# Queries stored slice by slice, mix weights loaded in quarters, the residual added in SBUF: one transformer block on eight cores

**Profiler page.** One profiled execution on the slowest core, in us unless ns is written; L12 is line 12 of the kernel. 1 busy time (PEld: TensorE's weight loads), 2 busy tenths in 40 slices (PEclk: granted clock), 3 DMA queues, 4 the chain that ended last, 5 costly groups with the idle time before them and its releaser, 6 DMA issues.

```text
span 1247.6 us, 22035 instructions; the slowest of 8 cores (1219.4 to 1247.6 us)
## 1 busy us (share of the span) xinstructions
PE 1017.1 (82%) x7146; PEld 676.4 (54%) x7214; DVE 877.7 (70%) x821; ACT 881.6 (71%) x1121; POOL 73.3 (6%) x92
## 2 busy tenths in 40 slices
PE   3897788988987988988778888865467776999997
PEld 1353455555555656666546666644356554844443
DVE  5321477555578887788967776785569989878863
ACT  2555677777678988888869888876578894555531
POOL 2002000000000000000000100100000000110110
PEclk9899999999999999999989999998788897999999
DMA  8924248611156468368986897799853424644443
GB/s 274 322 35 68 33 83 148 125 46 46 46 109 135 97 71 116 64 124 115 149 94 69 103 139 99 78 111 160 151 88 75 114 50 124 122 77 99 66 61 62
DMA packets 96896, 129.31 MB, mean 104 GB/s; under 512 B 63664, under 2 KB 82752, under 8 KB 95824
## 3 DMA queue, kind: packets, MB, share of 16 engines
q1 hardware_dynamic: 87344, 81.41, 33.3%
q0 software_dynamic: 9440, 46.46, 25.8%
HBM read 81.63 MB, written 60.92 MB: 114 GB/s over the span
## 4 chain that ended last, share of the span: by engine, by line
PE 50%; ACT 16%; DMA 11%; issue 10%; DVE 10%; SPq 1%; ACTq 0%; DVEq 0%
PE ps L339 12%; ACT eg L659 11%; PE ps L476 10%; PE ps L332 9%; PE ps L414 8%; PE ps L432 8%; DMA qsl<-qd 8%; DMA stage<-wq 2%; DVE eg L998 2%; DVE d L981 2%; DVE d L986 2%; ACT cxo L678 1%; ACT kT L547 1%; PE ps L330 1%; ACT vN L550 1%
## 5 line engine op out<-in xcount | busy, mean ns | idle before, releaser
L659 ACT ACTIVATE eg<-ps 128x912 bf16<-128x912 f32 x576 | 514.6, 931 | 54.7 <-PE ps L414 47.2
L414 PE MATMUL ps<-qsl,kT 128*128 128x228 bf16 x2304 | 326.1, 267 | 124.7 <-ACT eg L659 73.5
L432 PE MATMUL ps<-eg,vN 128*128 128x228 bf16 x2304 | 314.5, 268 | 9.7 <-DVE cxo L1007 5.1
L414 PEld LDWEIGHTS ps<-qsl,kT 128*128 128x128 bf16 x2304 | 203.3, 99 | 219.6 <-issue 186.4
L998 DVE TENSOR_TENSOR eg<-eg,rr 128x3648 bf16<-128x3648 bf16 x144 | 295.4, 2052 | 11.4 <-ACT rr L670 11.3
L981 DVE TENSOR_TENSOR d<-eg 128x1824 bf16<-128x1824 bf16 x144 | 159.1, 1105 | 146.3 <-ACT eg L659 145.9
L432 PEld LDWEIGHTS ps<-eg,vN 128*128 128x128 bf16 x2304 | 230.2, 100 | 20.5 <-issue 11.1
L332 PE MATMUL ps<-wv,xnT 128*128 128x512 bf16 x502 | 122.9, 385 | 19.3 <-ACT eg L659 14.0
L339 PE MATMUL ps<-xnT,wk 128*128 128x512 bf16 x486 | 113.8, 388 | 24.9 <-ACT eg L659 15.3
L339 PEld LDWEIGHTS ps<-xnT,wk 128*128 128x128 bf16 x512 | 49.0, 99 | 83.4 <-issue 31.2
L664 ACT ACTIVATE den<-den 128x912 f32<-128x912 f32 x72 | 69.9, 971 | 27.0 <-DVE den L991 26.7
(11 more groups left out here) (108 smaller groups left out, 742.2 us busy)
## 6 DMA issues: line engine op xcount, KB each, us to landing
out<-cxo POOLq DMA_DIRECT2D x27, 912.0 KB, 9.3
qsl<-qd SPq DMA_DIRECT2D x34, 456.0 KB, 8.1
xt<-x SPq DMA_DIRECT2D x24, 512.0 KB, 5.9
out<-cxo SPq DMA_DIRECT2D x9, 912.0 KB, 9.6
out<-xres POOLq DMA_DIRECT2D x9, 912.0 KB, 23.3
x<-out SPq DMA_DIRECT2D x9, 912.0 KB, 9.9
out<-go POOLq DMA_DIRECT2D x12, 456.0 KB, 7.5
xs<-x SPq DMA_DIRECT2D x8, 512.0 KB, 13.2
```

Of the source, the lines that this page charges most:

```text
L414: r = e.matmul(ps[:, o:o + W], kT[blk % 2][:, g * 1024 + kk * 128:g * 1024 + kk * 128 + 128], qsl[:, (s % 2) * GW + g * W:(s % 2) * GW + ( ...
L432: r = e.matmul(ps[:, o:o + W], vN[blk % 2][:, kk * D + g * 128:kk * D + g * 128 + 128], src[:, (m % 2) * GW + g * W:(m % 2) * GW + (g + 1) ...
L659: e.activation(eg[(n // 2) % RING][:, o:o + 4 * W], psap((u % 2) * 1024, [[512, 2], [1, 2 * W]]), AF.Exp, scale=1.0 / 32.0).then_inc(s_dr, 1)
```

**Timings so far.**

| | before |
|---|---|
| time, median of three runs (us) | 1256.72 |
| profiled execution, its own time (us) | 1249.16 |
| its span on the slowest core, and on all eight (us) | 1247.6; 1219.4 to 1247.6 |
| TensorE / VectorE / ScalarE busy, share of the span | 82% / 70% / 71% |
| packets of DMA, and those under 512 bytes | 96,896; 63,664 |
| issue to landing of `wkTs<-wfd` and `wrTs<-wfd`, 2048 KB each (us) | 63.5 and 61.8 |
| issue to landing of `qsl<-qd`, 34 of 456 KB, median (us) | 8.1 |
| issue to landing of `out<-xres`, 9 of 912 KB, median (us) | 23.3 |
| issue to landing of `x<-out`, 9 of 912 KB, median (us) | 9.9 |

**Task.**

```python
x = hidden_states                                   # (4, 4096, 1024) f32
h = layernorm(x)
q, k, v = h @ Wq + bq, h @ Wk + bk, h @ Wv + bv     # 8 heads of 128
s = einsum("bngh,bmgh->bnmg", q, k) / 32
x = x + einsum("bnmg,bmgh->bngh", softmax(s, axis=-1), v)   # over the heads g
n = layernorm(x)
n_prev = n shifted by one row
xr = mu_r * n + (1 - mu_r) * n_prev
xk = mu_k * n + (1 - mu_k) * n_prev
x = x + sigmoid(xr @ W_r.T) * (square(relu(xk @ W_k.T)) @ W_v.T)
```

**Change tried.** Four things change. The queries lie in `qd` slice by slice, so that a core's partition reads one run of 3,648 bytes a slice and not 8 of 456; each pair of heads is stored with three transfers. The mix weights `wkT` and `wrT` are loaded in four quarters each, at iterations 180 to 192 and 208 to 220, and not whole at 224. The attention adds up in a buffer `ctxd` of its own; `x1` is loaded from `xres`, and `ctxd` is added to it in SBUF by an accumulating transfer. The mix of chunks 1 to 4 is added to `x1` on VectorE and stored; that of chunk 0, whose `x1` is stored to `out` first, is added in memory as before. The diff, cut to its core:

```diff
-N_LOAD, N_SQUARE, N_TREE, N_SUMS, N_VAR, N_ROOT = 238, 242, (243, 245), 250, 251, 254
+N_LOAD, N_SQUARE, N_TREE, N_SUMS, N_VAR, N_ROOT = 230, 242, (243, 245), 250, 251, 254
+N_STORE = 246
 N_CENTRE, N_NORM, N_DIFF, N_MIXK, N_LOAD1 = 255, 259, 263, (267, 271), 266
-N_SQUARE1, N_TREE1 = 277, (281, 285)
+N_SQUARE1, N_TREE1 = 280, (282, 286)
+
+N_WK, N_WR = (180, 184, 188, 192), (208, 212, 216, 220)
...
-    qd = nc.dram_tensor("qd", [128, NH * NQ], BF16)
+    qd = nc.dram_tensor("qd", [128, NSL * GW], BF16)
+    ctxd = nc.dram_tensor("ctxd", [128, NSL * GW], F32)
...
-    x1 = at("x1", 8 * CW, F32, XNT0)
+    x1 = [at("x1_%d" % c, 8 * CW, F32, o) for c, o in enumerate((XNT0, XNT0, EG0 + 32 * CW, EG0 + 64 * CW, XNT0))]
...
         def square_x1(c):
-            e.wait_ge(d_x1, loaded[c])
+            e.wait_ge(d_x1[c % 2], loaded[c])
             if c:
                 e.wait_ge(s_mu, c)
             view = [[CW, 8], [1, width[c]]]
-            e.activation(ap(xsq, 0, view), ap(x1, 0, view), AF.Square).then_inc(s_xq, 1)
+            e.activation(ap(xsq, 0, view), ap(x1[c], 0, view), AF.Square).then_inc(s_xq, 1)
...
-            if c:
-                e.wait_ge(d_oa[d // 2], 16 * c)
+            if c == 1:
+                e.wait_ge(d_o0[d // 2], 16)
+            elif c:
+                e.wait_ge(d_oa[d // 2], 16 * (c - 1))
...
-        def add_last(d):
-            c, part = NCH - 1, ap(go[d // 2], (d % 2) * W, [[2 * W, 2], [1, W]])
+        def add_x1(c, d):
+            part = ap(go[d // 2], (d % 2) * W, [[2 * W, 2], [1, W]])
             e.wait_ge(s_tm, 8 * c + d + 1)
-            e.tensor_tensor(part, part, ap(x1, d * CW, [[W, 2], [1, W]]), op=OP.add).then_inc(s_fin, 1)
+            e.tensor_tensor(part, part, ap(x1[c], d * CW, [[W, 2], [1, W]]), op=OP.add).then_inc(s_fin, 1)
...
-                    if c == NCH - 1:
-                        add_last(d)
+                    if c:
+                        add_x1(c, d)
...
-            if s >= F0:
-                e.wait_ge(d_in, 16 * (s - F0 + 1))
-            e.dma_start(out_h.ap()[:, sl * GW:(sl + 1) * GW], cxo[:], accum_op=OP.add).then_inc(d_ca, 16)
-
-        def add_rows(f):
-            if f:
-                e.wait_ge(d_in, 16 * f)
-            e.dma_start(out_h.ap()[:, f * GW:(f + 1) * GW], xres_h.ap()[:, f * GW:(f + 1) * GW],
-                        accum_op=OP.add).then_inc(d_in, 16)
-
-        def add_out(c, k):
-            sl = slices[c]
-            e.wait_ge(s_tm, 8 * c + 2 * k + 2)
-            e.dma_start(bass.AP(out_h, sl[0] * GW + 2 * k * W, [[NSL * GW, 128], [GW, len(sl)], [1, 2 * W]]),
-                        ap(go[k], 0, [[2 * W, len(sl)], [1, 2 * W]]), accum_op=OP.add).then_inc(d_oa[k], 16)
+            e.dma_start(ctxd.ap()[:, sl * GW:(sl + 1) * GW], cxo[:], accum_op=OP.add).then_inc(d_ca, 16)
+
+        def add_rest(c):
+            e.wait_ge(d_xr[c % 2], loaded[c])
+            e.wait_ge(d_ca, 16 * (F0 - NSL + slices[c][-1] + 1))
+            for k, sl in enumerate(slices[c]):
+                e.dma_start(ap(x1[c], k * W, [[CW, 8], [1, W]]), bass.AP(ctxd, sl * GW, [[NSL * GW, 128], [W, 8], [1, W]]),
+                            accum_op=OP.add).then_inc(d_x1[c % 2], 16)
+
+        def add_out(k):
+            e.wait_ge(s_tm, 2 * k + 2)
+            e.wait_ge(d_o1, 16)
+            e.dma_start(out_h.ap()[:, 2 * k * W:2 * k * W + 2 * W], go[k][:, 0:2 * W],
+                        accum_op=OP.add).then_inc(d_o0[k], 16)
...
-            if 2 * NSL < s <= 3 * NSL:
-                add_rows(s - 2 * NSL - 1)
-        for c in range(NCH - 1):
-            for k in range(4):
-                add_out(c, k)
-        e.wait_ge(d_ca, 16 * (SEGS - NSL))
+            if s == F0 + 1:
+                add_rest(0)
+            if s == F0 + 5:
+                add_rest(1)
+        add_rest(2)
         for k in range(4):
-            e.wait_ge(d_oa[k], 16 * (NCH - 1))
+            add_out(k)
+        add_rest(3)
+        add_rest(4)
+        for k in range(4):
+            e.wait_ge(d_o0[k], 16)
...
-        def store_q(c, i):
-            if i % 2 == 0:
-                e.wait_ge(s_qh, 4 * c + i // 2 + 1)
-            else:
-                e.wait_ge(s_dr, use["Q", c, i // 2] + 1)
-            src = qse[i] if c < 2 else qst[8 * (c - 2) + i]
-            e.dma_start(bass.AP(qd, i * NQ + c * 512, [[NH * NQ, 128], [1, 512]]),
-                        src[:]).then_inc(d_qe[i] if c < 2 else d_qt[c - 2], 16)
+        def store_q(c, p):
+            e.wait_ge(s_dr, use["Q", c, p] + 1)
+            src, o = (qse, 2 * p * 512) if c < 2 else (qst, (8 * (c - 2) + 2 * p) * 512)
+            for sl in range(512 * c // W, (512 * c + 511) // W + 1):
+                lo, hi = max(sl * W, 512 * c), min(sl * W + W, 512 * c + 512)
+                e.dma_start(bass.AP(qd, sl * GW + 2 * p * W + lo - sl * W, [[NSL * GW, 128], [W, 2], [1, hi - lo]]),
+                            ap(src, o + lo - 512 * c, [[512, 2], [1, hi - lo]])
+                            ).then_inc(d_qe[p] if c < 2 else d_qt[c - 2], 16)
...
-            e.dma_start(qsl[:, (s % 2) * GW:(s % 2) * GW + GW], bass.AP(qd, sl * W, [[NH * NQ, 128], [NQ, 8], [1, W]])
-                        ).then_inc(d_ql[s % 2], 16)
+            e.dma_start(qsl[:, (s % 2) * GW:(s % 2) * GW + GW], qd.ap()[:, sl * GW:(sl + 1) * GW]).then_inc(d_ql[s % 2], 16)
...
-            e.dma_start(out_h.ap()[:, s * GW:(s + 1) * GW], cxo[:]).then_inc(d_cx, 16)
-
-        def load_x1(c):
+            e.dma_start(ctxd.ap()[:, s * GW:(s + 1) * GW], cxo[:]).then_inc(d_cx, 16)
+
+        def load_rest(c):
             if c == 0:
                 e.wait_ge(s_fill, last_of_chunk[7] + 1)
                 e.wait_ge(s_xn, 33)
+            elif c == 1:
+                e.wait_ge(s_xc, 1)
+                e.wait_ge(d_o1, 16)
+            elif c < 4:
+                e.wait_ge(s_cx, 2 * NIT)
             else:
-                e.wait_ge(s_xc, c)
-            e.wait_ge(d_ca, 16 * (F0 - NSL + slices[c][-1] + 1))
+                e.wait_ge(s_fin, 8)
             for k, sl in enumerate(slices[c]):
-                e.dma_start(ap(x1, k * W, [[CW, 8], [1, W]]), bass.AP(out_h, sl * GW, [[NSL * GW, 128], [W, 8], [1, W]])
-                            ).then_inc(d_x1, 16)
+                e.dma_start(ap(x1[c], k * W, [[CW, 8], [1, W]]), bass.AP(xres_h, sl * GW, [[NSL * GW, 128], [W, 8], [1, W]])
+                            ).then_inc(d_xr[c % 2], 16)
+
+        def store_first():
+            e.wait_ge(d_x1[0], loaded[0])
+            e.dma_start(bass.AP(out_h, 0, [[NSL * GW, 128], [W, 8], [1, W]]),
+                        ap(x1[0], 0, [[CW, 8], [1, W]])).then_inc(d_o1, 16)
+
+        def store_out(c, k):
+            sl = slices[c]
+            e.wait_ge(s_fin, 8 * (c - 1) + 2 * k + 2)
+            e.dma_start(bass.AP(out_h, sl[0] * GW + 2 * k * W, [[NSL * GW, 128], [GW, 2], [1, 2 * W]]),
+                        ap(go[k], 0, [[2 * W, 2], [1, 2 * W]])).then_inc(d_oa[k], 16)
...
-        def load_wf(wi, dst):
+        def load_wf(wi, dst, r4, count=1):
             e.wait_ge(d_wf[wi], 64)
-            e.dma_start(ap(dst, 0, [[D, 8], [1, D]]),
-                        wfd[wi].ap().rearrange("(cj p) d -> p cj d", p=128)).then_inc(d_fl[wi], 16)
+            e.dma_start(ap(dst, 2 * r4 * D, [[D, 2 * count], [1, D]]),
+                        wfd[wi].ap()[r4 * 256:(r4 + count) * 256, :].rearrange("(cj p) d -> p cj d", p=128)
+                        ).then_inc(d_fl[wi], 16)
...
-            if n == 224:
-                load_wf(0, wkT)
-                load_wf(1, wrT)
+            if n in N_WK:
+                e.wait_ge(s_fill, use["K", 7, 3] + 1)
+                load_wf(0, wkT, N_WK.index(n))
+            if n in N_WR:
+                e.wait_ge(s_fill, last_of_chunk[7] + 1)
+                load_wf(1, wrT, N_WR.index(n))
             if n == N_LOAD:
-                load_x1(0)
+                load_rest(0)
+            if n == N_STORE:
+                store_first()
             if n == N_LOAD1:
-                load_x1(1)
+                load_rest(1)
...
-        load_wf(2, wvT)
-        for c in range(2, NCH):
-            load_x1(c)
+        load_wf(2, wvT, 0, 4)
+        load_rest(2)
+        load_rest(3)
+        for c in range(1, NCH - 1):
+            for k in range(4):
+                store_out(c, k)
+            if c == 1:
+                load_rest(4)
```

More of the change, by code:

```diff
@@ L142, in build_nc @@
     xt = [at("xt%d" % i, D, F32, XT0 + 4096 * i) for i in range(2)]
-    qst = [at("qst%d" % i, 512, BF16, KV0 + 32768 + 1024 * i) for i in range(16)]
+    qst = at("qst", 16 * 512, BF16, KV0 + 32768)
     bvz = at("bvz", D, BF16, BVZ0)
@@ L158, in build_nc @@
         (EG0, EG0 + 16384, KV0 + 32768, KV0 + 16384, EG0, EG0 + 16384))]
-    qse = [at("qse%d" % i, 512, BF16, EG0 + 32768 + 1024 * i) for i in range(8)]
+    qse = at("qse", 8 * 512, BF16, EG0 + 32768)
     bvhi = at("bvhi", D, BF16, EG0 + 40960)
@@ L201, in build_nc @@
     d_tr = [sem("d_tr%d" % i) for i in range(2)]
```

(91 more changed lines are left out.)

**Effect.** The edit cost 4.1% of the run time.

The kernel with the change took 1305.43 us (median of four runs, 1301.94 to 1306.36), the kernel before 1252.93 us (median of four, the three of above and one more). The ratio is 1.0409, with a 95% interval of 1.0354 to 1.0465: slower by about 4%, where 1239 us had been predicted.

What follows compares the result with a forecast made beforehand. In attention the limit was taken to pass between TensorE, ScalarE and VectorE, except where DMA is late. Terms 20 + 6 - 7 - 1 = 18 us saved gave 1238.7 us, predicted as 1239 us, range 1221 to 1258 us.

Steps and rivals of the forecast that it cites:

- 128 long runs instead of 1024 short ones: Attention's query loads: the new slice layout makes each load this, part of relieving a wait counted at 20 us.
- the late query loads: Attention around 840 to 930 us: TensorE stood still 24.6 us for query slices; 20 us counted as saved.
- other late loads and for the clock: Attention: an estimated 6 us saved beyond the query wait, with the clock granted at 0.80 there.
- The two steps to x1: Rows reaching SBUF by load, then accumulation: 1 us added to ScalarE's waits, already 12.4 us.
- what comes early elsewhere covers most: Reason for adding only 1 us for the rows' second step: earlier arrivals elsewhere cover most of it.
- VectorE's additions: Channel mix chunks 1 to 3: 24 additions of 0.633 us overfill each chunk by about 2.5 us; 7 us added.
- The way to the other side: Strongest slower case, 1282 us: VectorE and x1 costs, half the 20 us returning; slower by over 1% had chance 0.14.
- VectorE's 15.2 us on TensorE's path: Slower case, channel mix chunks 1 to 3: all 15.2 us of added VectorE work delays TensorE.
- 20 us more of waiting for `x1`: Slower case, rows reaching SBUF: the second step, accumulation, stops ScalarE for 20 us more.

**Why the prediction was wrong.**

The prediction was 1239 us, 18 us saved; the kernel took 1305.43 us, against 1252.93 us before. The main cause is the storing of the queries, which the prediction did not price at all: the mean core takes 50.4 us longer and is 41.2 us late at iteration 40 of 288 already, and with the new storing and loading of queries alone in the kernel before it is 40.4 us late there.

**What failed: the query part was counted on its loading side alone.** I wrote that a query load is "128 long runs instead of 1024 short ones", and that is so: loads land in 4.2 us instead of 8.1. But the 32 stores of 128 runs of 1024 bytes became 48 stores with 12,288 runs of 112 to 456 bytes. The sum has no term for them. With the query part alone in the kernel before, iteration 40 of the attention begins at 310.7 us instead of 270.3, as in the whole change (311.5), and the kernel is 2.3% slower (ratio 1.0193 to 1.0266). Cutting the same bytes into more and shorter runs is what costs: with the old layout kept, cutting each 1024-byte run into two of 512 bytes, with nothing else changed, made the kernel 4.5% slower (1.0389 to 1.0515); splitting each store into two transfers of whole 1024-byte runs changed nothing that shows (0.9987 to 1.0063), nor did storing two heads with one transfer (0.9998 to 1.0065). The stores lie on the path because ScalarE writes its next results over the tiles that they read from, and because the transposes behind them in SyncE's queue wait with them; on the profiled core ScalarE stood 24.5 us for the stores themselves. Why cutting these runs in three at the slices' borders in the old layout cost 100 us by iteration 40, and the change's stores with runs of the same lengths 40 us, stays open.

The Trainium skill, "DMA: Bandwidth & Descriptors", Specifications, puts the smallest transfer for full rate at 512 bytes, with a read-modify-write below. The runs of the change lie below that, and their stores were slow; but 512-byte runs cost 52 us by iteration 40 here as well, so in this case the measurement goes further than the page.

**The gain: the right size, the owner not named.** I counted 20 us for the late query loads around 840 to 930 us and 6 us for other late loads and for the clock. Iterations 208 to 240, which hold that stretch, went from 102.4 to 75.3 us: 27.1 us as a mean of the cores, of which 21.3 us were TensorE's waits for query slices; after, there are none on any core. The prediction named the two whole weights as what the loads share the queue with, and counted one gain for all three lighter parts. The weights in quarters alone won 11.6 us there and nothing in the kernel's time (1251.74 us beside 1248.94). The residual part alone, with both weights still loaded whole, won 23.5 us: it drops nine additions from memory to memory of 23.3 us each, the last four of which were issued in this stretch, and the whole weights then land in 24.3 and 34.9 us. The query part alone won 6.6 us. The change has three cures for one wait, worth 41.7 us apart and 27.1 us together.

**The two steps to x1: the term was mis-sized.** I added 1 us, as "what comes early elsewhere covers most". It measured 11.9 us where chunk 0's rows come in (iterations 240 to 244, 24.4 us instead of 12.5) and 19.5 us between chunks 0 and 1 (45.8 instead of 26.3). Before, the rows of chunk 2 were loaded in one step as soon as the buffer was free and landed in time; after, the load waits for the end of the attention, and the accumulation waits for the load. ScalarE, which works on chunk 2's rows ahead of chunk 1's relu, stood 26.2 us for it. With the residual part alone in the kernel before both stretches are as long (23.6 us and 45.6 us), and the kernel is 0.9% slower (ratio 1.0057 to 1.0124). Loading chunk 2's rows four iterations earlier brought the second one from 45.8 to 40.2 us; the accumulation's own time remained.

**VectorE's additions: right in the sum, partly by luck.** I expected 7 us over three chunks, about 2.5 us each. From chunk 1 to chunk 4 the mix took 122.1 us instead of 117.6, 4.5 us more. But the two stretches from chunk 2 to chunk 4 took 43.5 and 43.4 us instead of 39.3, some 4 us more each, and the one from chunk 1 to chunk 2 was 3.8 us shorter, as chunk 1 begins late. That the additions are the whole of these 4 us was not tried apart.

The way to the other side that I gave, 1282 us from VectorE's 15.2 us on TensorE's path and 20 us more of waiting for `x1`, had the second part right in kind (the two places cost 31.4 us) and did not name the largest loss, the stores.

**What to carry to other kernels.**

When a layout is changed to make reading cheaper, count the runs of the writing side, too: the same bytes in runs of half the length (512 bytes instead of 1024) cost 52 us here, where twice the number of transfers cost nothing that shows. Before a gain is given to one of several parts that relieve the same stretch, remember that a wait can be won only once. And where a load becomes a load and an accumulation behind it, look up what allows the first one to start; the second then begins a full landing later (16.4 us on the profiled core, for chunk 2's rows).

**What the runs showed of the hardware that was not expected.**

Stores to memory in runs of 512 bytes cost more than those of the same bytes in runs of 1024. As a mean of the eight cores, the packets of all query stores kept the 16 DMA engines busy for 79 us each, against 26 us; a packet of the first two chunks' stores took 208 ns, against 125 ns for twice the bytes, while the median packet took less (27 to 29 ns against 46 to 48). In the stretch around the last stores the DMA engines were busy 0.72 of the time at 81 GB/s, against 0.59 at 102 GB/s for the same number of transfers with whole runs. By the addresses in the code most of these runs, the long ones too, do not begin at multiples of 512 bytes, and whether that matters was not tried. Splitting or joining transfers, 16, 32 or 64 of them for the same 4 MB, moved nothing beyond 0.7% (the widest interval ends at 1.0065).

The whole weights of 2048 KB landed in 63.5 and 61.8 us beside the additions of the residual in memory, and in 24.3 and 34.9 us in the kernel with the residual part alone, which has none. That kernel also loads the first rows of `x1` earlier, so the additions are the likely cause and not a shown one.
